# Three cross attentions: the order of transposes, score exponentials and copies between TensorE and ScalarE, and fill matmuls between them

## The chip, the cores and the metric

One NeuronCore of a Trainium2 chip runs the whole program in one launch. The metric is the device time of one execution in microseconds; lower is better. PE is TensorE, ACT ScalarE, DVE VectorE, POOL GpSimd and SP SyncE, as the profile names them.

## The reference, cut to what matters

A decoder of four layers over x of shape (8, 112, 256), each layer a self attention, a cross attention against a context of (8, 375, 192) and a feed-forward part, each with a residual and a layer norm. The change touches three of the four cross attentions, for 16 heads of width 16:

```python
q = x @ Wq + bq                        # (8, 112, 256)
k, v = ctx @ Wk + bk, ctx @ Wv + bv    # (8, 375, 256)
s = q_h @ k_h.T / 4                    # per head, 112 x 375
# L0_xattn: s clipped to +-10000; L1_xattn: s masked
p = softmax(s)
y = concat_h(p @ v_h) @ Wo + bo        # L3_xattn: relu(. @ W1 + b1) @ W2 + b2
x = layernorm(x + y)
```

## The kernel before, in words

Each engine has its own instruction stream, written out by hand; an engine runs its stream strictly in the order written and waits on semaphores that the others raise. Everything is float32. `cross(sub)` exists once per engine and serves three sub-layers, which differ by flags: **clip** (L0_xattn, `sub.clip`, two tile copies on ACT), **mask** (L1_xattn, `sub.mask`) and **mlp** (L3_xattn, `sub.mlp`).

`cross_steps` walks over 8 batches in 4 steps each, g = 0 to 3, four heads to a step. It calls `step(b, g, p, back, more, one, two)` with `back[k]` the batch and group of k steps ago, `more` if a next batch follows, and `one`/`two` if output work of batch b-1 or b-2 is due. Batches 2 to 5 run in a hardware loop, two to a turn; after the last batch 7 or 8 steps drain. In one step PE does:

- `scores` (L1163): four heads of this step, one into each of banks 0 to 3. DVE reads each bank into `c_sc` with a running minimum (L2626 mask, L2629 else); in clip heads 0 and 1 are clipped together (L2607) and then reduced by one instruction (L2609). ACT makes the exponentials of them (`exps`, L1901) into `c_pr`; in clip POOL bounds heads 2 and 3 (L3066).
- `transposes(b, g, p, t)` for t = 0, 1, 2 (L1176): the `c_pr` of two steps ago, 125 context rows at a time, alternately into banks 4 and 5. ACT (`tile`, L1911) or DVE (L2638) copies each to `c_pts`. t=2 uses the bank of t=0, and so waits for that copy.
- `values` (L1190): the product with V for the step before that one, into bank 6 (`OT`).
- a piece of the next batch, all of them through bank 7, `TL`: `q_in` at g=0 (L1136), `keys` at g=1 and g=2 (L1144), `value_rows` of this batch three times, at g=1, 2, 3 (mlp: 2, 3, 3; L1150). ACT copies each out (L1880, L1886, L1892), and the next user of `TL` waits for that copy (`cq_done`, `ck_done`, `cv_done`).
- output work, also through `TL`: `output_rows` (L702) at g=3 for batch b-1, DVE's `output_normed` (L2128, L2129), `output_columns` (L708), DVE's `output_columns` (L2134), `project_out` (L715; mlp: `hidden` L1199 and L1208), DVE's `residual` and `stats`, POOL's root, DVE's `rows_out`, and `rows_t` (L696), which ACT copies to `xT` (`rows_in`, L1712).

`warm(out, n)` is a matmul of 128x128 on n columns of a constant whose result nobody reads; it stands already before a stage and in the drain (`idle`).

## Time and profile before

| | |
|---|---|
| median of 3 runs | 1871.51 us (1869.66 to 1875.09) |
| the profiled execution | 1875.09 us, its span 1873.3 us |
| PE, DVE, ACT, POOL busy | 88%, 50%, 37%, 23% of the span |
| mean granted TensorE clock | 0.938 of 2.4 GHz |
| scores of clip, mask, mlp: first to last | 157.8 to 325.6, 680.1 to 851.6, 1430.2 to 1603.4 us |

The page gives busy times for the whole span. A row of the windows view gives a stretch, its length, for PE, PEld (weight load), DVE, ACT and POOL in this order the busy time and the instructions, then the mean granted clock (1.00 is 2.4 GHz, 0.50 is 1.2 GHz), the share of the DMA engines and GB/s. A row of the timeline gives start, length, engine, line, operation, result and operands, shapes, how many instructions were merged, and in brackets how long the engine sat idle before and what ended that. A matmul in float32 is two instructions here, a transpose one. The end of a matmul is modelled, so the time that a group takes from PE is best read from its start to the start of the next.

### The profile page before, as it was taken

Reading aid. Unit: us, or ns where it says so; the run is one execution under the profiler, and the core shown is the slowest. Engines: PE = TensorE matmul, PEld = TensorE weight load, DVE = VectorE, ACT = ScalarE, POOL = GpSimd, SP = SyncE. Lnnn points to the kernel's source line nnn. Section 1 sums busy time; section 2 is a strip of 40 time slices with the busy share of each in tenths; the row PEclk is TensorE's granted clock in tenths of the full one; section 3 lists DMA queues with packets and bytes.
Section 4 is the critical chain, followed back from the end, with each engine's and each line's share of the span. In section 5 each row is a group of like instructions: output and inputs, shape, how many; then the busy total and the mean of one; then the engine's idle time right before and its main releaser. Section 6 shows DMA issues by size and latency. Waiting matters only on the chain.

```text
span 1873.3 us, 40714 instructions
## 1 busy us (share of the span) xinstructions
PE 1647.7 (88%) x14604; PEld 1314.3 (70%) x14604; DVE 932.9 (50%) x2522; ACT 695.0 (37%) x1618; POOL 426.4 (23%) x683
## 2 busy tenths in 40 slices
PE   7998999899957889997996789985897999899998
PEld 6775676689945657665786556663785777689897
DVE  2555777411125557675211552346344667565765
ACT  2335776132312346551222215541563655311110
POOL 2225676400034411102001433331121011000101
PEclk9999999789978999998898899996998999999999
DMA  9001000289940010000796000001001000023232
GB/s 377 2 1 41 14 13 17 70 310 324 316 142 14 1 35 16 15 8 16 270 311 233 11 30 13 20 8 33 1 1 52 14 13 7 24 71 110 82 121 65
DMA packets 38813, 150.91 MB, mean 81 GB/s; under 512 B 5760, under 2 KB 16640, under 8 KB 27136
## 3 DMA queue, kind: packets, MB, share of 16 engines
q1 hardware_dynamic: 36352, 143.33, 22.3%
q0 software_dynamic: 2304, 5.51, 1.0%
q8 instruction: 96, 1.57, 0.4%
q14 instruction: 61, 0.50, 0.1%
HBM read 129.02 MB, written 19.79 MB: 79 GB/s over the span
## 4 chain that ended last, share of the span: by engine, by line
PE 70%; DVE 11%; issue 6%; DMA 5%; POOL 4%; ACT 3%; SPq 1%; DVEq 0%; ACTq 0%; POOLq 0%
PE bank L1547 6%; PE bank L1176 6%; PE bank L1560 6%; PE bank L1163 4%; PE bank L1503 4%; PE bank L1504 4%; PE bank L1505 4%; PE bank L1144 3%; PE bank L715 3%; PE bank L1150 3%; PE bank L1190 3%; DMA xrow<-slots 2%; PE bank L724 2%; PE bank L816 1%; PE bank L1416 1%
## 5 line engine op out<-in xcount | busy, mean ns | idle before, releaser
L1901 ACT ACTIVATE arena<-big,nm 112x375 f32<-112x375 f32 x384 | 215.4, 603 | 33.0 <-DVE nm L2626 22.2
L1176 PEld LDWEIGHTS bank<-cst,arena 112*125 112x125 f32 x1152 | 150.7, 193 | 66.1 <-issue 31.5
L1176 PE MATMUL bank<-cst,arena 112*125 112x112 f32 x1152 | 169.1, 284 | 7.8 <-ACT big L1911 5.0
L2909 POOL TENSOR_TENSOR mv<-mv,cst 112x1 f32<-112x1 f32 x104 | 23.5, 226 | 642.9 <-DVE mv L2102 642.5
L2026 ACT ACTIVATE htile<-bank,wup 128x128 f32<-128x128 f32 x280 | 79.8, 368 | 182.1 <-PE bank L1547 182.0
L1547 PE MATMUL bank<-xtile,wup 128*128 128x128 f32 x1120 | 134.8, 280 | 0.1
L1547 PEld LDWEIGHTS bank<-xtile,wup 128*128 128x128 f32 x1120 | 131.8, 197 | 0.9 <-DVE xtile L2722 0.8
L1712 ACT COPY xT<-bank 128x224 f32<-128x224 f32 (+1 forms) x96 | 33.3, 347 | 251.0 <-PE bank L696 245.1
L1560 PE MATMUL bank<-wdn,htile 128*128 128x256 f32 x560 | 126.3, 380 | 0.0
L2734 DVE COPY yrow<-bank 128x256 f32<-128x256 f32 x35 | 14.9, 425 | 221.5 <-PE bank L1560 221.5
L696 PE MATMUL bank<-cst,xln 112*128 112x112 f32 x176 | 39.6, 312 | 94.5 <-DVE xln L2108 82.9
L2629 DVE TENSOR_SCALAR_CACHE_REDUCE big<-bank 112x375 f32<-112x375 f32 x192 | 96.2, 544 | 37.2 <-PE bank L1163 35.5
L1560 PEld LDWEIGHTS bank<-wdn,htile 128*128 128x128 f32 x560 | 104.0, 191 | 12.6
L1911 ACT COPY big<-bank 125x448 f32<-125x448 f32 x128 | 67.5, 528 | 112.9 <-PE bank L1176 112.5
L2638 DVE COPY big<-bank 125x448 f32<-125x448 f32 x160 | 95.3, 621 | 26.9 <-PE bank L1176 26.7
L3066 POOL TENSOR_SCALAR arena<-arena,c_lo 112x375 f32<-112x375 f32 x64 | 97.8, 1542 | 41.7 <-ACT c_lo L1905 41.6
L696 PEld LDWEIGHTS bank<-cst,xln 112*128 112x128 f32 x176 | 20.5, 158 | 118.4 <-DVE xln L2108 93.6
L1163 PE MATMUL bank<-big,arena 32*112 32x375 f32 x768 | 97.9, 526 | 6.0 <-POOL arena L3057 1.8
L2062 ACT ACTIVATE tmp<-bank,ffs 128x448 f32<-128x448 f32 x48 | 30.5, 636 | 184.0 <-PE bank L1505 184.0
L3182 POOL DMA_INDIRECT route<-slots,arena x24 | 23.4, 974 | 299.8 <-DMA slots<-yrow 294.4
L689 PE MATMUL bank<-ffs 128*128 128x256 f32 (+1 forms) x274 | 87.9, 472 | 1.9 <-ACT scratch L2038 1.1
L1150 PE MATMUL bank<-wat,ctxb 96*125 96x256 f32 x288 | 79.8, 401 | 3.0 <-DVE res L2141 1.6
(345 smaller groups left out, 3588.4 us busy)
## 6 DMA issues: line engine op xcount, KB each, us to landing
wup<-in_moe_up SPq DMA_DIRECT2D x35, 1028.0 KB, 7.1
wdn<-in_moe_dn SPq DMA_DIRECT2D x35, 1024.0 KB, 6.1
vspace<-in_ring SPq DMA_DIRECT2D x40, 512.0 KB, 4.0
slots<-mlpw SPq DMA_DIRECT2D x11, 1024.0 KB, 24.8
ctxb<-in_ctxT SPq DMA_DIRECT2D x32, 281.2 KB, 3.1
xrow<-slots SPq DMA_DIRECT2D x35, 128.0 KB, 5.2
slots<-yrow SPq DMA_DIRECT2D x35, 128.0 KB, 6.9
wat<-in_pack SPq DMA_DIRECT2D x1, 2464.5 KB, 11.7
```

Of the source, the lines that this page charges most:

```text
L689: pe.matmul(out[:, 0:n], f("rhsT")[:, 0:128], f("rhsT")[:, 0:n], start=True, stop=True)
L1150: mm = pe.matmul(out[0:KT, 0:DM], ctxb[:, p, k, t * KT:(t + 1) * KT], wv[:, k, :], start=(k == 0), stop=(k == 1))
L1163: pe.matmul(bank[j][0:T, 0:S2], c_qm[rows, p, g // 2, g % 2, :], c_kT[rows, p, g // 2, :], start=True, stop=True).then_inc(cs_ready, 1)
L1176: mm = pe.transpose(bank[4 + (3 * g + t) % 2][0:KT, j * T:(j + 1) * T], c_pr[:, g, j, t * KT:(t + 1) * KT], ident[0:T, 0:T])
L1503: pe.matmul(out, weights[0], rows[0], start=start, stop=False)
L1547: mm = pe.matmul(bank[2 + 2 * (g % 2) + m // 4][:, m % 4 * ROWS:(m % 4 + 1) * ROWS], wup[:, g % 3, k * HID + 128 * m:k * HID + 128 * m + 1 ...
L1560: mm = pe.matmul(bank[6 + g % 2][:, 0:DM], htile[:, g % 2, k, :], wdn[:, g % 3, k * DM:(k + 1) * DM], start=(k == 0), stop=(k == 7))
L1901: nc.scalar.activation(c_pr[:, g, j, :], c_sc[:, g % 2, j, :], ACT.Exp, bias=nm[:, p, h:h + 1], scale=-1.0).then_inc(cexp_done, 1)
L2026: ins = nc.scalar.activation(htile[:, g % 2, m, :], bank[2 + 2 * (g % 2) + m // 4][:, m % 4 * ROWS:(m % 4 + 1) * ROWS], func, bias=wup[:, ...
L2629: ins = dve.tensor_scalar(c_sc[:, g % 2, j, :], bank[j][0:T, 0:S2], -CLAMP if sub.clip else LOWEST, CLAMP if sub.clip else -LOWEST, ALU.ma ...
L2638: dve.tensor_copy(c_pts[:, g % 2, t, :], bank[4 + (3 * g + t) % 2][0:KT, 0:4 * T]).then_inc(ct1_done, 1)
L3066: ins = nc.gpsimd.tensor_scalar(c_pr[:, g, j, :], c_pr[:, g, j, :], c_lo[:, p, h:h + 1], 1.0, ALU.max, ALU.min)
```

## The change

It reorders instructions of PE, ACT and DVE inside these steps, and adds fill matmuls on PE; nothing is removed. POOL and SP stay as they are.

- PE: t=0 stands right behind the scores in every step; at g=0, t=1 moves behind `q_in`. t=2 moves behind the piece of `TL` work: at g=1 behind `value_rows`, at g=2 behind `value_rows` (and behind `rows_t` in clip and mask), at g=3 behind `rows_t` and `output_rows`. `values` always follows t=2. `output_columns` of mlp moves from g=0 of batch b to the end of g=3 of the batch before.
- PE: `warm_turns` waits for the copy of t=0 and does one fill of n columns into the bank of t=2. Clip has 512, 512+256 and 512 columns in steps 1, 2, 3, mask 192, 192+256 and 256, mlp 192 in step 2 and 192+256 in step 3.
- ACT: the exponentials of heads 0 and 1 come before `q_in`, `keys` and g=3's `value_rows`, in all three; before, clip did them behind these, mask and mlp did one ahead and one behind.
- DVE: for mlp, `output_columns` becomes the first piece of g=0, and `output_normed` goes ahead of head 3.

```diff
@@ -1177,6 +1177,11 @@
                                           c_pr[:, g, j, t * KT:(t + 1) * KT], ident[0:T, 0:T])
                     mm.then_inc(ct_ready, 1)
 
+                def warm_turns(b, g, p, n):
+
+                    wait_tile(pe, sub, b, g, 0)
+                    warm(bank[4 + (3 * g + 2) % 2], n)
+
                 def values(b, g, p):
                     wait_tile(pe, sub, b, g, sub.act_tiles - 1)
                     wait_tile(pe, sub, b, g, 2)
@@ -1244,20 +1249,17 @@
                             warm(bank[3], 256)
 
                 def step(b, g, p, back, more, one, two):
-
                     if back[0]:
                         scores(b, g, p)
+                    if back[2]:
+                        transposes(*back[2], 0)
                     if g == 0:
-                        if two and sub.mlp:
-                            output_columns(sub, b - 2)
-                        if back[2]:
-                            transposes(*back[2], 0)
-                            transposes(*back[2], 1)
                         if more:
                             pe.wait_ge(cob_done, at(sub, "t1", b - 2, 1))
                             pe.wait_ge(cv_done, at(sub, "c3", b - 1, 3))
                             q_in(b + 1, 1 - p, TL)
                         if back[2]:
+                            transposes(*back[2], 1)
                             transposes(*back[2], 2)
                         if back[3]:
                             values(*back[3])
@@ -1270,8 +1272,6 @@
                                 idle(b, 1)
                             project_out(b - 2)
                     if g == 1:
-                        if back[2]:
-                            transposes(*back[2], 0)
                         if more:
                             pe.wait_ge(cq_done, at(sub, "c1", b + 1, 1))
                             if two and sub.mlp:
@@ -1281,13 +1281,16 @@
                             keys(b + 1, 1 - p, 0, TL)
                         if back[2]:
                             transposes(*back[2], 1)
-                            transposes(*back[2], 2)
+                        if back[0] and back[2] and not sub.mlp:
+                            warm_turns(*back[2], 512 if sub.clip else 192)
                         if back[0] and not sub.mlp:
                             if more:
                                 pe.wait_ge(ck_done, at(sub, "c2", b + 1, 1))
                             else:
                                 y_taken(b - 2)
                             value_rows(b, p, 0, TL)
+                        if back[2]:
+                            transposes(*back[2], 2)
                         if back[3]:
                             values(*back[3])
                         if two and sub.mlp:
@@ -1295,8 +1298,6 @@
                                 pe.wait_ge(ck_done, at(sub, "c2", b + 1, 1))
                             project_out(b - 2)
                     if g == 2:
-                        if back[2]:
-                            transposes(*back[2], 0)
                         if more:
                             if not sub.mlp:
                                 pe.wait_ge(cv_done, at(sub, "c3", b, 1))
@@ -1307,7 +1308,8 @@
                             keys(b + 1, 1 - p, 1, TL)
                         if back[2]:
                             transposes(*back[2], 1)
-                            transposes(*back[2], 2)
+                        if back[0] and back[2]:
+                            warm_turns(*back[2], 512 if sub.clip else 192)
                         if back[0]:
                             if more:
                                 pe.wait_ge(ck_done, at(sub, "c2", b + 1, 2))
@@ -1316,46 +1318,51 @@
                             else:
                                 pe.wait_ge(cv_done, at(sub, "c3", b, 1))
                             value_rows(b, p, 0 if sub.mlp else 1, TL)
-                        if back[3]:
-                            values(*back[3])
                         if two and not sub.mlp:
                             idle(b, 4)
                             if back[0]:
+                                warm_turns(*back[2], 256)
                                 pe.wait_ge(cv_done, at(sub, "c3", b, 2))
                             rows_t(sub, b - 2, p)
+                        if back[2]:
+                            transposes(*back[2], 2)
+                        if back[3]:
+                            values(*back[3])
                     if g == 3:
                         if back[0] and sub.mlp:
                             pe.wait_ge(cv_done, at(sub, "c3", b, 1))
                             value_rows(b, p, 1, TL)
-                        if back[2]:
-                            transposes(*back[2], 0)
-                        if back[0] and not sub.mlp:
+                        elif back[0]:
                             pe.wait_ge(cv_done, at(sub, "c3", b, 2))
                             if two:
                                 pe.wait_ge(xt_done, xt_at(sub, b - 2))
                             value_rows(b, p, 2, TL)
                         if back[2]:
                             transposes(*back[2], 1)
+                        if back[0] and back[2] and sub.mlp:
+                            warm_turns(*back[2], 192)
+                        elif back[0] and back[2]:
+                            warm_turns(*back[2], 512 if sub.clip else 256)
                         if back[0] and sub.mlp:
                             pe.wait_ge(cv_done, at(sub, "c3", b, 2))
                             value_rows(b, p, 2, TL)
-                        if back[2]:
-                            transposes(*back[2], 2)
+                        if back[0] and back[2] and sub.mlp:
+                            warm_turns(*back[2], 256)
                         if (one or two) and back[0]:
                             pe.wait_ge(cv_done, at(sub, "c3", b, 3))
                         if two and sub.mlp:
                             idle(b, 3)
                             rows_t(sub, b - 2, p)
-                        if back[3] and sub.mlp:
-                            values(*back[3])
                         if one:
                             idle(b, 3 if not sub.mlp else 1)
                             if two:
                                 pe.wait_ge(xt_done, xt_at(sub, b - 2))
                             output_rows(sub, b - 1)
-                        if back[3] and not sub.mlp:
+                        if back[2]:
+                            transposes(*back[2], 2)
+                        if back[3]:
                             values(*back[3])
-                        if one and not sub.mlp:
+                        if one:
                             idle(b, 1)
                             output_columns(sub, b - 1)
                     if routing and isinstance(b, int) and b >= B - 2:
@@ -1925,26 +1932,22 @@
                 def step(b, g, p, back, more, one, two):
                     if g == 1 and two and sub.mlp:
                         hidden(b - 2)
-                    if g == 3 and back[0] and sub.mlp:
-                        value_rows(b, p, 1)
                     if back[2]:
                         tile(*back[2], 0)
-                    if back[0] and not sub.clip:
-                        exps(b, g, p, (0,))
+                    if back[0]:
+                        exps(b, g, p, (0, 1))
                     if g == 0 and more:
                         q_in(b + 1, 1 - p, TL)
                     if g in (1, 2) and more:
                         keys(b + 1, 1 - p, g - 1, TL)
-                    if g == 3 and back[0] and not sub.mlp:
-                        value_rows(b, p, 2)
-                    if back[0]:
-                        exps(b, g, p, (0, 1) if sub.clip else (1,))
-                    if g == 3 and back[0] and sub.mlp:
-                        value_rows(b, p, 2)
+                    if g == 3 and back[0]:
+                        value_rows(b, p, 1 if sub.mlp else 2)
                     if back[0]:
                         exps(b, g, p, (2,))
                     if back[2] and sub.act_tiles == 2:
                         tile(*back[2], 1)
+                    if g == 3 and back[0] and sub.mlp:
+                        value_rows(b, p, 2)
                     if g == 1 and back[0] and not sub.mlp:
                         value_rows(b, p, 0)
                     if g == 2 and back[0]:
@@ -2644,7 +2647,7 @@
                 y_at = 1 if sub.mlp else 0
 
                 def step(b, g, p, back, more, one, two):
-                    if two and g == 0 and not sub.mlp:
+                    if two and g == 0:
                         output_columns(sub, b - 2)
                     if two and g == y_at + 1:
                         residual(sub, b - 2, p)
@@ -2652,13 +2655,11 @@
                         output_in(sub, b - 1, cpv_done, at(sub, "c4", b - 1, 4))
                     if back[0]:
                         scores_in(b, g, p, (0, 1))
-                    if two and g == 0 and sub.mlp:
-                        output_columns(sub, b - 2)
                     if two and g == y_at + 2:
                         rows_out(sub, b - 2, p)
                     if back[0]:
                         scores_in(b, g, p, (2,))
-                    if one and g == 3 and not sub.mlp:
+                    if one and g == 3:
                         output_normed(sub, b - 1)
                     if back[0]:
                         scores_in(b, g, p, (3,))
@@ -2666,8 +2667,6 @@
                         tile(*back[2], 1)
                     if back[2]:
                         tile(*back[2], 2)
-                    if one and g == 3 and sub.mlp:
-                        output_normed(sub, b - 1)
                     if two and g == y_at + 1:
                         stats(sub, b - 2, p, 0)
                     if g == 3 and more and sub.mask:
```

## Rows read from the trace of the kernel before

**Rows 1.** The page: busy time of each engine over the whole span.
```profile
PE 1647.7 (88%) x14604; PEld 1314.3 (70%) x14604; DVE 932.9 (50%) x2522; ACT 695.0 (37%) x1618; POOL 426.4 (23%) x683
```

**Rows 2.** Windows: one steady batch of clip, mask, mlp; then mask's whole stage.
```profile
238.49:260.19 21.70, 21.10 (x217) 15.21 (x217) 16.44 (x41) 15.69 (x36) 15.05 (x14) 1.00 0.05 14
736.46:758.27 21.81, 21.47 (x217) 15.27 (x217) 15.74 (x50) 13.46 (x28) 2.89 (x6) 1.00 0.08 20
1513.79:1538.80 25.01, 23.84 (x237) 17.79 (x236) 15.36 (x48) 14.32 (x32) 2.90 (x6) 1.00 0.05 12
680.09:857.26 177.17, 170.16 (x1619) 120.31 (x1619) 122.46 (x415) 103.16 (x216) 23.91 (x44) 0.94 0.06 15
```

**Rows 3.** Timeline of clip's step g=1, all engines.
```profile
243.84 0.90 PE L1163 MATMUL bank<-big,arena 32*112 32x375 f32 x8
...
244.67 0.69 PE L1176 MATMUL bank<-cst,arena 112*125 112x112 f32 x4
...
245.19 1.44 PE L1144 MATMUL bank<-ctxb,wat 96*128 96x375 f32 x4
...
245.87 0.94 DVE L2609 TENSOR_REDUCE nm<-big 112x2 f32<-112x750 f32 x1
...
246.47 1.02 PE L1176 MATMUL bank<-cst,arena 112*125 112x112 f32 x8
...
246.67 0.57 ACT L1886 ACTIVATE big<-bank,wat 128x375 f32<-128x375 f32 x1 [0.75 <-PE bank L1144]
...
247.15 1.59 ACT L1901 ACTIVATE arena<-big,nm 112x375 f32<-112x375 f32 x3
...
247.34 1.09 PE L1150 MATMUL bank<-wat,ctxb 96*125 96x256 f32 x4
...
248.36 0.78 PE L1190 MATMUL bank<-big,vspace 125*32 125x112 f32 x24
...
249.07 0.90 PE L1163 MATMUL bank<-big,arena 32*112 32x375 f32 x8
```

**Rows 4.** Timeline of the same clip batch, g=0 and g=2 to g=3.
```profile
242.79 1.12 PE L715 MATMUL bank<-wat,big 128*112 128x256 f32 x4
...
254.29 0.38 ACT L1892 COPY vspace<-bank 125x256 f32<-125x256 f32 x1
...
254.88 0.41 PE L696 MATMUL bank<-cst,xln 112*128 112x112 f32 x2 [0.50 <-ACT vspace L1892]
...
255.22 1.02 PE L1163 MATMUL bank<-big,arena 32*112 32x375 f32 x8
...
258.43 0.60 PE L702 MATMUL bank<-cst,arena 128*112 128x128 f32 x4
...
258.96 0.78 PE L1190 MATMUL bank<-big,vspace 125*32 125x112 f32 x24
```

**Rows 5.** Timeline of mask's step g=1.
```profile
742.18 0.90 PE L1163 MATMUL bank<-big,arena 32*112 32x375 f32 x8
...
744.16 0.61 ACT L1901 ACTIVATE arena<-big,nm 112x375 f32<-112x375 f32 x1
```

**Rows 6.** Timeline of an mlp batch: q_in, scores of g=1 and g=3.
```profile
1517.04 1.14 PE L1136 MATMUL bank<-xT,wat 128*128 x8 [0.86 <-DVE big L2134]
...
1521.23 0.90 PE L1163 MATMUL bank<-big,arena 32*112 32x375 f32 x8
...
1532.73 0.90 PE L1163 MATMUL bank<-big,arena 32*112 32x375 f32 x8
```

**Rows 7.** Timeline: the three fills ahead of clip's first step.
```profile
155.73 1.47 PE L689 MATMUL bank<-ffs 128*128 128x256 f32 x6
```

**Rows 8.** Timeline and window of mask's cold stretch.
```profile
759.42 1.13 PE L1176 MATMUL bank<-cst,arena 112*125 112x112 f32 x8
...
762.67 2.04 PE L1136 MATMUL bank<-xT,wat 128*128 x8 [2.13 <-DVE big L2134]
...
761.41:768.24 6.83, 5.57 (x40) 4.64 (x40) 3.49 (x11) 2.58 (x6) 1.08 (x2) 0.50 0.01 2
```

## The prediction, made before the changed kernel had run

> **What bounds the kernel now.** I read three views in this order: the page, a table of windows for one steady batch of each changed stage, and the timeline of such a batch on PE, DVE and ACT. The page shows PE busy 1647.7 us of 1873.3, more than any other engine [rows 1]. That is an average over twelve sub-layers, and the change touches three of them, so the question is what ends last inside a cross attention. The windows are one batch of L0_xattn (clip), L1_xattn (mask) and L3_xattn (mlp): 21.70, 21.81 and 25.01 us, with PE busy 21.10, 21.47 and 23.84, DVE and ACT only 13 to 16, and the granted clock 1.00 (2.4 GHz) [rows 2]. Four steps (g=0 to 3) make a batch and eight batches a stage; the first is shorter.
>
> The timeline says why PE is full. In clip's step g=1 the starts of PE's groups are: scores 243.84, transposes t0 244.67, keys 245.19, t1+t2 246.47, value rows 247.34, values 248.36, next scores 249.07 [rows 3]. From start to start: 0.83, 0.52, 1.28, 0.87, 1.02, 0.71, sum 5.23, with no idle entry. So this order hides every answer from ACT and DVE, and tightly: ACT's key copy runs 246.67 to 247.24 and the value rows, which go into the same bank TL, start at 247.34. Only 0.1 us is spare there. Anything that makes ACT's copies later, or adds a matmul, lengthens the step.
>
> **The change, part by part.** PE's matmuls of the reference are all kept. No DMA and nothing of SP or POOL is changed; the context loads fill 5 to 8% of the DMA engines in these windows [rows 2] and stay hidden.
>
> *(a) ACT: both exps(0,1) go ahead of q_in and keys (and, at g=3, of value_rows).* In clip, heads 0 and 1 get their minimum from one reduce that ends 245.87+0.94 = 246.81, which is 2.97 after the scores start [rows 3]. Before, the key copy (ready at 2.83) went first. Now ACT waits for the reduce, then does two exps (three take 1.59, so 0.53 each), then copies the keys: 2.97+0.1+1.06+0.57 = 4.70. TL is free then, not at 3.40. In mask the minimum comes per head, so exp 0 starts at 744.16-742.18 = 1.98 [rows 5] and the key copy ends at 1.98+1.06+0.57 = 3.61.
>
> *(b) PE: t2 goes behind the value rows, and a fill (warm_turns) before them.* Behind the key copy there are now value rows 1.02, a single t2 (a single group takes 0.52) and values 0.71, instead of value rows and values. New step g=1: clip 4.70+1.02+0.52+0.71 = 6.95 (before 5.23). Mask 3.61+2.25 = 5.86 (+0.6). The fill itself: three fills of 256 columns took 1.47 us [rows 7], 0.49 each, so 0.98 for 512, 0.37 for 192. In clip PE reaches it at 0.83+0.52+1.28+0.52 = 3.15 and leaves at 4.13, before 4.70: nothing, hidden under the wait of (a). In mask 3.15+0.37 = 3.52 against 3.61: nothing. Were that wait not there, each fill would cost its full length.
>
> *(c) g=2 (clip, mask).* rows_t needs ACT's copy of the value rows. Before, the values ran in between and hid it almost: rows_t started 0.21 after that copy ended [rows 4]. Now nothing does but a fill of 256. Clip: value rows 4.70, ready about 1.13 later (their group takes 1.09), copied 0.38 to 6.21, rows_t 0.21 later, and its 0.34 (254.88 to 255.22), t2 0.52, values 0.71: 7.99, before 6.15 (249.07 to 255.22). Mask the same from 3.61: 6.90.
>
> *(d) g=3.* Before, ACT copied the last value rows ahead of the exps. Now clip: reduce 2.97, two exps to 4.13, copy to 4.51, output_rows about 4.6 (before 258.43-255.22 = 3.21 [rows 4]), then t2 and values between it and output_columns. output_rows to values is 0.53, and from the values to the next scores, output_columns included, 1.23 [rows 4]: 4.60+0.53+0.52+1.23 = 6.88, before 4.97. DVE normalises under t2 and the values. Late next is its scores_in(3), about 6.7, still ahead of the next scores. Mask: 1.98+0.15+1.06+0.37, output_rows 3.65: 5.95.
>
> *(e) g=0 (clip, mask).* project_out waits for q_in's copy, now about 2.97+0.1+1.06+0.60 = 4.73, then takes 243.84-242.79 = 1.05 [rows 3, 4]: 5.80, before 243.84-238.49 = 5.35 [rows 2, 3]. In mask the copy is done at 3.8, when PE is not yet there (4.3, DVE's late tiles holding q_in until about 1.8): 5.4, about as before.
>
> *(f) mlp.* output_columns moves from behind the scores of g=0 to the end of g=3, and DVE takes it first. Before, q_in waited 0.86 for it and started 1517.04-1513.79 = 3.25 into a step of 7.44 [rows 2, 6]. Now q_in can start at about 1.75 (DVE's two late tile copies, then 0.39): with one transpose group more behind it (0.43), 7.44-1.50+0.43 = 6.37: -1.1. g=1: the same pieces, 0. g=2: as (b) in mask, +0.6. g=3 (before 6.07 [rows 2, 6]): value rows t=2 wait for ACT's copy of t=1, now behind two exps: 2.0+0.1+1.06+0.37, 3.5. Then 1.13 and 0.37 for their own copy: rows_t at 5.2, ACT's rows_in to 6.1, output_rows 6.25, and t2, values, output_columns all behind that: 6.25+0.53+0.52+1.23 = 8.5: +2.4. The fills of 192 and 256 lie in these waits.
>
> **The sum.** Batch lengths: clip 5.80+6.95+7.99+6.88 = 27.6 against 21.7, +5.9. Mask 5.4+5.86+6.90+5.95 = 24.1 against 21.8, +2.3. Mlp -1.1+0+0.6+2.4 = +1.9. Six full batches of each: 61. The first and last batches have only some of these terms; in the last no keys are made, so the fill is partly bare: I estimate 8, 4 and 4. Total +77. Cold stretches of the clock in these stages (below) may vanish or come: I take 2 off. The profiled execution is 1875.1 (span 1873.3), so 1950; the median of the three runs is 3.6 lower: **1947 us**.
>
> **Bounds.** The dear unknown is ACT's queue. Below: if the copies stayed as early as now, (a) to (d) shrink to the bare fills, 45 us in all (R1). I take the waits and not this, as rows 3 leave 0.1 us for two exps of 0.53. Above: the waits also cool the clock (R3), at most 3 us for each.
>
> **Rivals.**
> *R1, only the fills cost.* If ACT's copies are not on the path, PE pays its added columns: clip 3x512+256 = 1792, mask 896, mlp 640 a batch, 3328 in all, at 0.49 per 256 [rows 7]: 6.4 us, by 8 batches 51, less 6 for mlp's g=0: about 1915. Against it: the 0.1 us of spare in rows 3.
> *R2, faster: the clock.* The fills keep PE at 2.4 GHz. The dearest stage in this is mask: over its 177.17 us the mean clock is 0.94 [rows 2], which is 21 us at half the full clock, at most half of them lost: 10. With mlp's q_in wait (6) and a few in clip that gives about 1853. It decides only if the fills fit waits that exist already; a clip batch has 21.70-21.10 = 0.60 us idle, and its fills take 3.4. In the steady batches the clock has nothing to give back.
> *R3, much slower: the clock falls in the new waits.* In mask, t0+t1 at 759.42 and then 2.13 of waiting put the clock at 1.2 GHz; q_in then took 2.04 [rows 8] instead of 1.14 [rows 6]. The cold stretch was 6.83 us long [rows 8], of which at most half is lost, about 3. In the new g=3 of mlp PE has from 5.0 to 7.3 only transposes and waits. Before, in g=0 of mlp, such a stretch of 2.0 us left the clock at 1.00 [rows 2, 6]. If it falls once a batch there and in clip's g=3, 14 to 21 times by 3 us: 1990 to 2010; in one stage only, 1968.
> The Trainium skill bears on R3 ("TensorE: Matmul & The Clock Gate", Part 4, PE-mode transpose): a transpose does not count as busy time for the clock as a matmul does. By that rule t2, output_rows and rows_t are as good as idle, and the time would be R3's; the steady batches of before, a quarter transposes, stayed at 1.00.
> *R4, no change within 0.3%* (what a measurement of this kernel can tell from nothing): the waits would have to be offset by chance.
>
> **How the numbers follow.** Forecast 0.68 (own range 1925 to 1972), R1 0.10, R2 0.06, R3 0.13, R4 0.03. From R1 to half of R3 is 1908 to 1985, about 0.85. Faster 0.06, same 0.03, slower 0.91.
>
> **What would show it.** Right: in clip g=1 the key copy stands behind two exps, PE idles before the value rows until "ACT big L1886" (now no entry), scores to scores 6.9; rows_t 6.4 and output_rows 4.6 after their scores; a clip batch 27 to 28 us, mask 24, mlp 26 to 27; DVE and ACT busy times unchanged. Wrong: a batch near 25 in clip with the value rows unheld (R1); clock under 0.95 in the steady windows (R3); a clip batch under 22 (R2). The largest single risk is clip, which carries over half of the sum.

## The result and the profile after

| | median us | runs | ratio to before, 95% interval |
|---|---|---|---|
| before | 1870.59 | 4 (1867.31 to 1875.09) | |
| changed | 1947.64 | 4 (1945.11 to 1952.02) | 1.0409 [1.0381, 1.0437] |

The changed kernel is 4.1% slower. Its profiled execution took 1949.32 us (span 1947.5, mean granted clock 0.942), against 1875.09: 74.2 more. Line numbers behind L1176 are shifted: exps L1908, the q_in, key and value-row copies L1887, L1893 and L1899, `tile` L1918 on ACT and L2641 on DVE, the clip reduce L2612, `values` L1195.

The page of the changed kernel answers to [rows 1]: PE carries 166 instructions and 52 us more, while DVE and ACT do what they did.

```profile
PE 1699.9 (87%) x14770; PEld 1340.0 (69%) x14770; DVE 935.3 (48%) x2522; ACT 693.1 (36%) x1618; POOL 427.2 (22%) x683
```

Windows of the changed kernel, a steady batch of clip, mask and mlp, then mask's whole stage, answering to [rows 2]:

```profile
231.37:258.33 26.96, 24.48 (x225) 16.30 (x225) 16.80 (x43) 15.85 (x36) 15.15 (x14) 1.00 0.04 13
785.12:809.26 24.14, 23.30 (x225) 16.42 (x225) 15.72 (x50) 13.14 (x28) 2.90 (x6) 1.00 0.06 16
1551.99:1578.77 26.78, 25.61 (x244) 18.74 (x243) 14.88 (x49) 14.10 (x32) 2.90 (x6) 1.00 0.04 12
723.08:911.24 188.16, 174.76 (x1621) 122.91 (x1621) 120.37 (x405) 99.11 (x211) 20.84 (x41) 0.97 0.05 12
```

In clip PE's busy time rose by 3.38 (24.48 - 21.10), the fills, and the batch by 5.26 (26.96 - 21.70): with all the padding PE still stands idle 2.48 us a batch, where it was 0.60. The clock is 1.00 in all three, as before, so the steady batches did not grow by a lower clock.

Timeline of the changed kernel, clip's step g=1, PE, DVE and ACT, answering to [rows 3]:

```profile
237.06 0.90 PE L1163 MATMUL bank<-big,arena 32*112 32x375 f32 x8
...
238.41 1.44 PE L1144 MATMUL bank<-ctxb,wat 96*128 96x375 f32 x4
...
239.09 0.93 DVE L2612 TENSOR_REDUCE nm<-big 112x2 f32<-112x750 f32 x1
...
240.06 1.10 ACT L1908 ACTIVATE arena<-big,nm 112x375 f32<-112x375 f32 x2 [0.91 <-DVE nm L2612]
240.11 1.04 PE L689 MATMUL bank<-ffs 128*128 128x512 f32 x2
...
241.07 0.55 ACT L1893 ACTIVATE big<-bank,wat 128x375 f32<-128x375 f32 x1
...
241.67 1.13 PE L1150 MATMUL bank<-wat,ctxb 96*125 96x256 f32 x4 [0.52 <-ACT big L1893]
...
242.64 0.59 PE L1176 MATMUL bank<-cst,arena 112*125 112x112 f32 x4
...
243.16 0.79 PE L1195 MATMUL bank<-big,vspace 125*32 125x112 f32 x24
...
243.87 0.90 PE L1163 MATMUL bank<-big,arena 32*112 32x375 f32 x8
```

This is the mechanism in clip's g=1. The keys come 1.35 after the scores, as before. ACT idles 0.91 until DVE's reduce, makes two exponentials, and only then copies the keys, which have long been ready: the copy ends 241.62 - 237.06 = 4.56 into the step, before 3.40. The value rows go into the same bank, so PE waits, with a fill inside the wait and 0.52 of idle behind it; before, that entry wasn't there. Behind the value rows a single t2 has been added (242.64 to 243.16). The step is 6.81 long, before 5.23.

The same batch, g=2 and g=3, PE alone, answering to [rows 4]:

```profile
250.26 0.39 PE L696 MATMUL bank<-cst,xln 112*128 112x112 f32 x2 [0.21 <-ACT vspace L1899]
...
251.73 0.90 PE L1163 MATMUL bank<-big,arena 32*112 32x375 f32 x8
...
256.14 0.65 PE L702 MATMUL bank<-cst,arena 128*112 128x128 f32 x4 [0.72 <-ACT vspace L1899]
256.63 0.59 PE L1176 MATMUL bank<-cst,arena 112*125 112x112 f32 x4
257.15 0.78 PE L1195 MATMUL bank<-big,vspace 125*32 125x112 f32 x24
257.86 0.41 PE L708 MATMUL bank<-cst,arena 112*128 112x112 f32 x2
258.33 0.90 PE L1163 MATMUL bank<-big,arena 32*112 32x375 f32 x4
```

`rows_t` starts 6.39 after its scores (243.87) and `output_rows` 4.41 after its own (251.73); behind it the two groups that the change put there, t2 and values, run in the open.

Last, mlp's step g=3 of the changed kernel, PE and ACT:

```profile
1570.47 0.90 PE L1163 MATMUL bank<-big,arena 32*112 32x375 f32 x8
...
1573.88 1.13 PE L1150 MATMUL bank<-wat,ctxb 96*125 96x256 f32 x4 [0.24 <-ACT vspace L1899]
...
1575.65 0.38 PE L696 MATMUL bank<-cst,xln 112*128 112x112 f32 x2 [0.21 <-ACT vspace L1899]
...
1576.17 0.35 ACT L1719 COPY xT<-bank 128x224 f32 x1 [0.75 <-PE bank L696]
...
1576.64 0.65 PE L702 MATMUL bank<-cst,arena 128*112 128x128 f32 x4 [0.61 <-ACT xT L1719]
```

The chain copy, value rows, copy, rows_t, rows_in, output_rows reaches `output_rows` 6.17 into the step, and 2.13 more follow.

Step lengths, from the starts of the scores, in one steady batch of each stage (before, then changed; the numbers for before are those of [rows 2] to [rows 6] where they stand there; b=4 of clip, b=3 of mask and b=4 of mlp before, b=3 of each after):

| | g=0 | g=1 | g=2 | g=3 | first to last scores |
|---|---|---|---|---|---|
| clip | 5.35, 5.69 | 5.23, 6.81 | 6.15, 7.86 | 4.97, 6.60 | 167.8, 212.8 |
| mask | 5.72, 5.89 | 5.23, 5.80 | 5.57, 6.85 | 5.29, 5.61 | 171.5, 188.2 |
| mlp | 7.44, 6.41 | 6.27, 6.27 | 5.23, 5.80 | 6.07, 8.30 | 173.2, 187.2 |

Mlp's b=4 has the longest g=0 of its steady batches. In b=3 before it is 6.95, so from the same batch to the same batch mlp's g=0 fell by 0.54, and not by 1.03.

The stages grew by 45.0, 16.6 and 14.0: 75.7 together, against 74.2 for the execution. Nothing of note changed elsewhere.

### The profile page after: what moved, and what is told of

Read it like the earlier page. It is cut to its first block, busy times and chain, and to the rows that moved or that the text cites. A ratio compares the mean times of both kernels' runs of the same rounds, so it can differ in the third digit from the quotient of the medians.

```text
span 1947.5 us, 41123 instructions
## 1 busy us (share of the span) xinstructions
PE 1699.9 (87%) x14770; PEld 1340.0 (69%) x14770; DVE 935.3 (48%) x2522; ACT 693.1 (36%) x1618; POOL 427.2 (22%) x683
## 3 DMA queue, kind: packets, MB, share of 16 engines
q0 software_dynamic: 2304, 5.51, 1.0%
q8 instruction: 97, 1.59, 0.3%
## 4 chain that ended last, share of the span: by engine, by line
PE 67%; DVE 11%; issue 8%; ACT 5%; DMA 5%; POOL 4%; SPq 1%; DVEq 0%; ACTq 0%; POOLq 0%
PE bank L1554 6%; PE bank L1567 5%; PE bank L1176 5%; PE bank L1163 4%; PE bank L1510 4%; PE bank L1511 4%; PE bank L1512 4%; PE bank L1195 3%; PE bank L1150 3%; PE bank L715 3%; DMA xrow<-slots 2%; PE bank L724 2%; PE bank L689 2%; PE bank L1144 2%; ACT arena L1908 2%
## 5 line engine op out<-in xcount | busy, mean ns | idle before, releaser
L1908 ACT ACTIVATE arena<-big,nm 112x375 f32<-112x375 f32 x384 | 218.8, 604 | 88.7 <-DVE nm L2612 30.9
L1176 PEld LDWEIGHTS bank<-cst,arena 112*125 112x125 f32 x1152 | 156.6, 193 | 73.9 <-issue 42.6
L1176 PE MATMUL bank<-cst,arena 112*125 112x112 f32 x1152 | 178.9, 285 | 6.3 <-ACT big L1918 3.8
L689 PE MATMUL bank<-ffs 128*128 128x256 f32 (+2 forms) x440 | 145.2, 454 | 2.8 <-ACT big L1918 1.2
L2641 DVE COPY big<-bank 125x448 f32<-125x448 f32 x160 | 96.2, 621 | 93.8 <-PE bank L1176 93.5
L1918 ACT COPY big<-bank 125x448 f32<-125x448 f32 x128 | 67.6, 530 | 155.4 <-PE bank L1176 155.4
L696 PEld LDWEIGHTS bank<-cst,xln 112*128 112x128 f32 x176 | 20.7, 160 | 127.2 <-DVE xln L2111 96.2
L689 PEld LDWEIGHTS bank<-ffs 128*128 128x128 f32 x440 | 87.1, 216 | 18.3 <-issue 4.6
```

What stands on the lines that cost most here:

```text
L689: pe.matmul(out[:, 0:n], f("rhsT")[:, 0:128], f("rhsT")[:, 0:n], start=True, stop=True)
L1176: mm = pe.transpose(bank[4 + (3 * g + t) % 2][0:KT, j * T:(j + 1) * T], c_pr[:, g, j, t * KT:(t + 1) * KT], ident[0:T, 0:T])
L1908: nc.scalar.activation(c_pr[:, g, j, :], c_sc[:, g % 2, j, :], ACT.Exp, bias=nm[:, p, h:h + 1], scale=-1.0).then_inc(cexp_done, 1)
L2641: dve.tensor_copy(c_pts[:, g % 2, t, :], bank[4 + (3 * g + t) % 2][0:KT, 0:4 * T]).then_inc(ct1_done, 1)
```

## The experiments

All were timed in rounds with the kernel before (median 1870.5 to 1872.8 in the three groups of runs). The three parts of the change are ACT's order, PE's order and the fills.

| run | median us | ratio to before [95%] |
|---|---|---|
| e1, changed, ACT's order of before | 1917.09 | 1.0242 [1.0207, 1.0277] |
| e2, before, ACT's new order | 1924.5 | 1.0287 [1.0234, 1.0340] |
| e3, changed without fills | 1968.37 | 1.0517 [1.0482, 1.0552] |
| e4, before with fills | 1904.34 | 1.0165 [1.0117, 1.0213] |
| e5, before, PE's new order | 1924.06 | 1.0261 [1.0223, 1.0298] |
| e6, before, two moves | 1869.1 | 0.9978 [0.9957, 0.9999] |
| e7, before, three moves | 1865.29 | 0.9957 [0.9937, 0.9978] |
| e8, changed, clip's fills doubled | 1948.71 | 1.0403 [1.0368, 1.0438] |
| e9, before, ACT's order and fills | 1925.72 | 1.0289 [1.0255, 1.0324] |
| e10, changed, ACT as before in clip's last two batches | 1940.85 | 1.0377 [1.0347, 1.0408] |
| e11, changed again, beside e10 | 1946.36 | 1.0399 [1.0362, 1.0436] |

### ACT's order, taken back and alone (e1, e2)

e1 is the changed kernel with ACT's `step` of before; e2 is the kernel before with ACT's `step` of the changed one, so its edit is this, and e1's is its reverse:

```diff
-                    if back[0] and not sub.clip:
-                        exps(b, g, p, (0,))
+                    if back[0]:
+                        exps(b, g, p, (0, 1))
                     if g == 0 and more:
                         q_in(b + 1, 1 - p, TL)
                     if g in (1, 2) and more:
                         keys(b + 1, 1 - p, g - 1, TL)
...
-                    if back[0]:
-                        exps(b, g, p, (0, 1) if sub.clip else (1,))
```

> The changed kernel with ACT's order of before (q_in and keys copied ahead of the two exponentials in clip, one exponential ahead of them in mask and mlp, value rows early at g=3); PE's order, the fills and DVE stay changed. Theory A (late copies hold PE): in a clip batch the value rows start about 0.7 us earlier in g=1, because now the fill and not the key copy ends last; g=2 and g=3 gain 0.5 to 0.7 each, g=0 0.3: 2.2 a batch, in mask and mlp 0.3 to 0.4; in all about -20, 1928 us. R1 (only the fills cost): ACT's order is nothing to PE, so the time stays at 1948. R3 (the clock): no change of the steady batches either, time at 1948 within 5.

> The kernel before with the changed ACT order alone; PE and DVE as before, no fills. Theory A: the key copy of clip ends 4.6 us after the scores instead of 3.4, and the value rows, which stand behind t1+t2 at 3.5, wait 1.1; g=2 +0.5, g=3 +1.3, g=0 +0.3: a clip batch 3.2 us longer (24.9). In mask only g=3 +0.4. In mlp value rows t=2 of g=3 wait: +0.8. Sum over 7 batches each 31: 1902 us. R1: 1871, since no fill is in it. R3: 1871 or a little above.

e1 took 1917.1, 30 under the changed kernel and not 20. Its steady clip batch is 24.1 (5.18, 6.03, 7.29, 5.61); mask's went from 24.1 to 23.5, mlp's stayed at 26.8. A clip batch gave back 2.7 to 2.9, where 2.2 was expected. So by stage, in the profiled executions, ACT's order is worth 19.4, 4.0 and -0.5 us: clip's affair. The two profiled executions differ by 24 in all and the medians by 30; e1's profiled one was the slowest of its four, and no profile shows the rest.

e2 gave the expected clip batch (25.1 to 25.6; 24.9 was expected), but 1924.5 and not 1902. The missed terms are mainly in two places. In mlp's g=3 the value rows wait 1.45 behind the two exps, and the step is 7.7 to 8.9 long, where 6.07 + 0.8 = 6.87 was expected; the longer ones have a stretch at 1.2 GHz. And clip's first batch is 22.5, with 10.2 us of cold clock, against 16.5. Timeline of e2, clip's g=1, PE and ACT:

```profile
234.00 0.90 PE L1163 MATMUL bank<-big,arena 32*112 32x375 f32 x8
...
237.00 1.11 ACT L1901 ACTIVATE arena<-big,nm 112x375 f32<-112x375 f32 x2 [0.92 <-DVE nm L2605]
238.01 0.55 ACT L1886 ACTIVATE big<-bank,wat 128x375 f32<-128x375 f32 x1
...
238.62 1.13 PE L1150 MATMUL bank<-wat,ctxb 96*125 96x256 f32 x4 [0.96 <-ACT big L1886]
```

With nothing else changed the key copy ends 4.56 into the step, exactly as in the changed kernel, and PE idles 0.96. That is step (a) by itself, and it makes the step 6.39 long, 1.16 more than before.

### The fills, taken out, added alone, doubled (e3, e4, e8)

```diff
 e3                 def warm_turns(b, g, p, n):
-                    wait_tile(pe, sub, b, g, 0)
-                    warm(bank[4 + (3 * g + 2) % 2], n)
+                    pass
 e8                 def warm_turns(b, g, p, n):
                     wait_tile(pe, sub, b, g, 0)
                     warm(bank[4 + (3 * g + 2) % 2], n)
+                    if sub.clip:
+                        warm(bank[4 + (3 * g + 2) % 2], n)
```

e4 is the kernel before with the same fills, of the same widths, each between t1 and t2 (g=2's two fills both there). Of its edit g=1 stands here:

```diff
                         if back[2]:
                             transposes(*back[2], 1)
+                        if back[0] and back[2] and not sub.mlp:
+                            warm_turns(*back[2], 512 if sub.clip else 192)
+                        if back[2]:
                             transposes(*back[2], 2)
```

> The changed kernel without the fills, everything else changed. Theory A: the fills lie inside the waits for ACT's copies, so the steady batches keep their lengths (26.9, 24.1, 26.7) and only the last batch of clip and mask, where no key copy is awaited, gets shorter by 1 to 3: 1944 us. R1: all 3328 columns a batch are paid, so 1948-51 = 1897. R3 in its other form, the fills hold the clock up: granted clock falls in the waits of the steady batches, each cold stretch costs up to 3 us, 1960 to 2000.

> The kernel before with the fills alone, the same numbers of columns a step as in the change, between t1 and t2; nothing is reordered. Here PE has no wait to hide them. Theory A and R1 agree: each fill costs nearly its length, clip 3.0 to 3.4 us a batch, mask 1.5 to 1.7, mlp 1.1 to 1.2, in all 40 to 50: 1911 to 1921 us. If the fills gave clock back (R2), less than that: under 1895, with a granted clock of 1.00 through the whole of each stage.

> The changed kernel with every fill of clip done twice (1792 columns more a batch). If the fills lie in the waits, as theory A says: by the changed kernel's steps the value rows of g=1 move from 4.61 to about 4.85, g=2 grows by 0.3 to 0.4, g=3 by nothing, the last batch by up to 2: 1950 to 1956 us, a clip batch 27.6. If a fill costs its length (R1): 3.0 a batch, 24 in all, 1972 us. A colder or warmer clock in clip's first and last two batches may shift this by 5 either way.

e3 is the study's surprise: without the fills the changed kernel is 20.7 us slower, 1968.4, at a mean clock of 0.915. Windows of e3, one batch of clip and one of mlp:

```profile
235.02:264.67 29.65, 25.63 (x217) 18.49 (x217) 16.98 (x43) 15.96 (x37) 15.11 (x14) 0.83 0.05 12
1568.23:1598.87 30.64, 28.42 (x237) 21.08 (x236) 15.10 (x49) 14.21 (x32) 2.89 (x6) 0.83 0.04 11
```

Both read 1.00 with the fills. A clip batch of e3 in which the clock stayed up (b=2):

```profile
208.11:235.02 26.91, 21.31 (x217) 15.16 (x217) 16.66 (x41) 15.85 (x36) 15.12 (x14) 1.00 0.04 12
```

Timeline of e3, PE at the end of an mlp batch, and the window of the cold stretch:

```profile
1590.37 1.04 PE L1150 MATMUL bank<-wat,ctxb 96*125 96x256 f32 x4
1591.24 0.59 PE L1176 MATMUL bank<-cst,arena 112*125 112x112 f32 x4
1592.42 1.13 PE L1150 MATMUL bank<-wat,ctxb 96*125 96x256 f32 x4 [0.58 <-ACT vspace L1898]
1594.19 0.38 PE L696 MATMUL bank<-cst,xln 112*128 112x112 f32 x2 [0.65 <-ACT vspace L1898]
1595.18 1.10 PE L702 MATMUL bank<-cst,arena 128*112 128x128 f32 x4 [0.61 <-ACT xT L1718]
1596.07 1.02 PE L1176 MATMUL bank<-cst,arena 112*125 112x112 f32 x4
```

```profile
1594.68:1604.92 10.24, 9.74 (x65) 7.67 (x65) 5.19 (x16) 4.08 (x9) 0.91 (x2) 0.50 0.11 31
```

The clock fell to 1.2 GHz amid the waits of g=3 (0.58, 0.65 and 0.61, with transposes around them), and came back 10.24 us later. The mlp batches b=3 to 5 took 30.4 to 30.7 each, against 26.7 to 27.1. A mask batch of e3 waits as long (0.33, 0.38, 0.39, 0.65 and 0.66), but spread over 20 us with real matmuls between, and kept its clock at 1.00 and its 24.1 us.

Where e3's clock stayed up, its batches are as long as with the fills: clip's b=2 takes 26.91 in both, mask's b=3 24.13 against 24.14. So at the same clock the fills in the waits cost nothing in mask either; all that their removal changed is the clock. The three stages grew by 7.5, 3.7 and 12.7 us over the changed kernel's.

e4 shows the fills' other face: where no wait covers them they cost nearly their length. Clip's g=1 went from 5.23 to 6.04, so 0.81 for a fill of 512, mask's from 5.23 to 5.51, 0.28 for 192. In all +34 (+24 to +43 in its four executions), where R1, at 0.49 for each 256 columns, had 51 for the same fills (its 1915 takes off 6 for mlp's g=0, which e4 leaves as it was).

e8 lengthened the fills until nothing was left of the wait. Timeline of e8, clip's g=1, PE:

```profile
239.82 0.90 PE L1163 MATMUL bank<-big,arena 32*112 32x375 f32 x8
...
242.87 1.90 PE L689 MATMUL bank<-ffs 128*128 128x512 f32 x4
244.61 1.03 PE L1150 MATMUL bank<-wat,ctxb 96*125 96x256 f32 x4
...
246.70 0.58 PE L1163 MATMUL bank<-big,arena 32*112 32x375 f32 x4
```

The idle entry is gone, the step is 6.88 against 6.81, and the time is 1948.7: the same, and even less than the 1950 to 1956 that were expected. Some 2.1 us of added matmuls a batch moved next to nothing (27.07 against 26.96), so the fills of clip aren't on the changed kernel's path; for mask e3 shows the same. R1 falls.

### PE's order alone, and ACT's order with the fills (e5, e9)

e5 is the kernel before with PE's `step` of the changed one and no fills, so that t2 stands behind the value rows, rows_t and output_rows. It has the waits from PE's side alone. e9 is e2 with e4's fills.

> The kernel before with the changed order of PE alone: t2 behind the TL work, values last, output_columns of mlp at the end of g=3; no fills, ACT and DVE as before. Theory A with what the earlier runs showed: the value rows start when the key copy is done (3.46 after the scores), and a single t2 stands behind them: g=1 5.63 instead of 5.23; g=2 is set by the copy of the value rows, behind which rows_t, t2 and values now stand, 7.3 in clip, 6.7 in mask; g=3 about as before in clip and mask. Clip batch 23.2, mask 23.1, mlp 27.5 to 28: 1908 us at a full clock. If waits without fills cool PE in mlp as they did in the run without fills (g=0 and g=3 of a batch 2 to 4 us longer), 1920 to 1935. If PE's order costs nothing by itself: 1871.

> The kernel before with the changed ACT order and with the fills between t1 and t2 (PE's and DVE's order as before): the cell that is missing between ACT alone (1924.5) and fills alone (1904.3). Theory A: in clip the fills lie inside the 1.0 us that PE waits for ACT already, so a clip batch stays at 25.3 to 25.6; mask and mlp, where ACT makes PE wait little, pay 1.1 and 0.4 a batch: 12 in all; what the clock lost in mlp's g=3 with ACT alone (three falls) comes back, 5 to 10. Result 1920 to 1930 us. If fills and waits simply added (no hiding): 1924 + 34 = 1958.

Windows of e5, two clip batches in a row:

```profile
219.50:242.62 23.12, 21.37 (x218) 15.26 (x217) 16.75 (x41) 15.75 (x37) 15.09 (x14) 1.00 0.06 15
242.62:267.34 24.72, 22.91 (x216) 16.47 (x216) 16.66 (x41) 15.73 (x37) 15.08 (x14) 0.93 0.04 12
```

A batch at full clock takes 23.1 (23.2 expected), but each second one has a stretch at 1.2 GHz and takes 24.7; mlp's take 27.9 to 30.7. So PE's order without the fills is +52, in part waits and in part clock.

e9 holds the clock at 1.00 in mlp, each g=3 now 7.67 long where e2 had 7.7 to 8.9, and yet the total is e2's: 1925.7 against 1924.5. By stage, from first to last scores, the fills gave back 3.5 us in mlp and took 4.0 in mask and 2.8 in clip; mask's g=2, where ACT's order leaves no wait for them, went from 5.72 to 6.28.

By the medians, added to the kernel before, ACT's order costs 54 us, PE's order 52, the fills 34; all three (with DVE's small moves) cost 77, not 140. ACT's order with the fills costs 53; PE's order with the fills (e1, DVE's moves included) 47; both orders without the fills (e3) 98. So the two orders nearly add, 54 and 52 against 98, and at full clock clip's g=1 shows it step by step: 1.16 from ACT's order (e2) and 0.43 from PE's (e5, 5.66 long) make 1.59, and the changed kernel has 1.58. What doesn't add is the fills: a cost of 34 in the full PE stream of before, about nothing on ACT's order alone (54 to 53), a gain of 5 on PE's alone (52 to 47), and a gain of 21 where both orders make waits (98 to 77).

### Clip's last two batches (e10, e11)

In clip's b=6, 38.27 long against 28.18, DVE does the next sub-layer's routing ahead of its score work. e10 gives those two batches ACT's order of before; e11 is the changed kernel once more beside it.

```diff
-                    if back[0]:
+                    late = sub.clip and isinstance(b, int) and b >= B - 2
+                    if back[0] and not late:
                         exps(b, g, p, (0, 1))
...
+                    if back[0] and late:
+                        exps(b, g, p, (0, 1))
```

> The changed kernel, with ACT's order of before in batches 6 and 7 of clip alone. There DVE does the routing of the feed-forward part ahead of the scores, the reduce of heads 0 and 1 ends 4.7 us after the scores instead of 3.0, and PE idled 2.28 and 2.40 us for the copies behind those exponentials. If that, as I now read it, is the term my estimate of 8 for the first and last batches lacked, batch 6 shrinks from 38.3 us to 32 or 33 and the kernel to about 1941, 5 to 8 below the changed one. If batch 6 is long for another reason (a cold clock that comes anyway, instruction loading), it stays above 36 and the time within 2 of the changed kernel.

> The changed kernel once more, on the chip and in the rounds of the one before it, as its yardstick: 1947.6 within 3 us, steady batches of 26.9, 24.1 and 26.7 us, batch 6 of clip 36 to 39.

Windows of b=6 in e10, then in e11:

```profile
314.03:345.35 31.32, 27.35 (x246) 19.78 (x245) 20.80 (x67) 16.52 (x38) 15.12 (x14) 0.95 0.00 1
```

```profile
310.47:347.94 37.47, 32.50 (x246) 22.46 (x245) 21.50 (x67) 16.75 (x38) 15.12 (x14) 0.82 0.00 1
```

b=6 is 6.2 shorter, and the medians differ by 5.5, as expected, though their intervals overlap. But this does not separate queue from clock: e1 has the same order there as e10 and 35.10 us, with two cold stretches of 6.83 like e11, where e10 has one of 3.41. Between e1 and e11, alike in clock, the order is worth 2.4. How the 6.2 splits stays open. The longest waits of PE there are 2.28 and 2.40 in the changed kernel; the one of 2.28 is in e11 too and in neither e1 nor e10 (changed kernel, timeline, PE, b=6):

```profile
335.67 1.13 PE L1150 MATMUL bank<-wat,ctxb 96*125 96x256 f32 x4 [2.28 <-ACT big L1893]
...
346.45 0.32 PE L702 MATMUL bank<-cst,arena 128*112 128x128 f32 x1 [2.40 <-ACT vspace L1899]
```

### The other way: shorten the waits that were there (e6, e7)

If copies that PE waits for should go first, the kernel before has room. e6 takes from the change only DVE's `output_columns` at the head of mlp's g=0, and puts ACT's value-row copy of g=2 ahead of its second tile; e7 also puts DVE's head 3 ahead of `output_normed`.

```diff
 DVE
-                    if two and g == 0 and not sub.mlp:
+                    if two and g == 0:
                         output_columns(sub, b - 2)
...
-                    if two and g == 0 and sub.mlp:
-                        output_columns(sub, b - 2)
...
 e7 alone
-                    if one and g == 3 and not sub.mlp:
-                        output_normed(sub, b - 1)
                     if back[0]:
                         scores_in(b, g, p, (3,))
+                    if one and g == 3 and not sub.mlp:
+                        output_normed(sub, b - 1)
 ACT
+                    if g == 2 and back[0]:
+                        value_rows(b, p, 0 if sub.mlp else 1)
                     if back[2] and sub.act_tiles == 2:
                         tile(*back[2], 1)
                     if g == 1 and back[0] and not sub.mlp:
                         value_rows(b, p, 0)
-                    if g == 2 and back[0]:
-                        value_rows(b, p, 0 if sub.mlp else 1)
```

> Not the change but what its study points to, on the kernel before: DVE does output_columns of mlp first in g=0, and ACT copies g=2's value rows in clip ahead of its second tile. Theory A (PE waits are few, each visible): q_in of mlp starts at 2.4 instead of 3.25 into g=0, -0.86 a batch; rows_t of clip starts 0.5 earlier, -0.5 a batch: 1862 us, 8 below. If such waits are covered by something else that is late next: 1870.

> As the two moves, and DVE reads head 3 of g=3 in clip and mask ahead of output_normed. The next scores then wait no more for that head (scores of g=0 take 0.83 instead of 1.2 to 1.4) and mask's q_in comes 0.6 earlier; output_columns comes at most 0.1 later. Theory A: another -0.3 a batch in clip and -0.6 in mask, 1857 us. Rival: output_normed is late next and output_columns takes the gain back: as the two moves, 1862.

Windows of e7, a batch of clip, mask and mlp:

```profile
219.13:240.54 21.41, 20.96 (x217) 15.04 (x217) 17.09 (x41) 15.91 (x38) 15.06 (x14) 1.00 0.06 16
731.26:752.55 21.29, 20.94 (x217) 15.06 (x217) 15.88 (x50) 13.24 (x28) 2.90 (x6) 1.00 0.07 18
1474.04:1497.84 23.80, 23.47 (x237) 17.52 (x237) 15.31 (x48) 14.42 (x32) 2.90 (x6) 1.00 0.05 13
```

The steps shrank where they should: clip's g=2 from 6.15 to 5.71, mlp's g=0 from 6.95 to 6.23, mask's g=0 from 5.71 to 5.19. The medians moved by less than expected, 1869.1 (1862 expected) and 1865.3 (1857 expected). e7's interval excludes no change: it is 0.43% faster than before, and the fastest kernel of the study. Its profiled execution, 1861.8, is 13 under the one of before, its median 6.5 under: half of that gap is that the profiled execution of before was 3.3 above its median, the other half that e7's was 3.5 under its own. In the profiled executions the three stages are 5.4 shorter in e6 and 12.1 in e7; e7's part includes less time at 1.2 GHz, and how much of it no run separates.

## Why the prediction was right, and where its terms missed

The forecast was 1947, the median 1947.64. The mechanism is the predicted one; that the sum came within 1 us is luck, since its terms erred both ways. The sizes of its steps are these:

- *(a)* The key copy was to end 4.70 into clip's g=1 and ends 4.56. e2 shows it alone. The two exps held the copy back 1.01 (240.06 to 241.07), not 1.06, and began 3.00 into the step, not 3.07.
- *(b)* 6.95 predicted, 6.81 measured (mask 5.86, 5.80). The fills were to cost nothing and did (e8). Their size was off: a fill of 512 made the step 0.81 longer alone (e4), where 0.98 was put. The 1.47 of [rows 7] is a length with its modelled end, and not the time to the next start, by which the other groups of PE were measured. Under the wait it made no difference.
- *(c)* 7.99 predicted, 7.86 measured, rows_t 6.39 after its scores (6.4). Mask 6.90 and 6.85.
- *(d)* Clip 6.88 predicted, 6.60 measured, output_rows at 4.41 and not 4.6. Mask 5.95 and 5.61.
- *(e)* Clip 5.80 predicted, 5.69 measured; mask 5.4 predicted, 5.89 measured. Mask's g=0 was mis-sized: I had it fall by 0.3 and it rose by 0.2.
- *(f)* Mlp 6.37, 6.27, +0.6, 8.5 predicted; 6.41, 6.27, 5.80, 8.30 measured. The gain in g=0 was mis-sized all the same: -1.1 was put, and it is -0.54 in b=3 (6.95 to 6.41) and -0.66 in b=4 (7.45 to 6.79), the batch of [rows 6]; the growth of g=3 was 2.2, where 2.4 was put.

**The batches and the edges.** From the same b to the same b, the steady batches b=2 to 5 grew by 4.8 to 5.3 in clip (predicted 5.9), by 2.3 to 2.7 in mask (2.3; b=4 by 3.6) and by 2.0 to 2.3 in mlp (1.9). The sum over the six full batches was to be 61, and is 65.6, because b=6 took 10.1, 5.3 and 2.3 and not a steady batch's share; the mis-sized term is that "six full batches" are not alike. The first and last batches were to add 8, 4 and 4, and added 10.7, -1.9 and 1.2. That mask's last batch came out 3.0 shorter was no term of the sum, which took 2 off for the clock in all: before, a cold stretch of 13.65 us began there, which this execution of the changed kernel lacks. So 77 was right as a sum of terms that erred both ways, by up to 6.

**The rivals.** R1 fails in e8: double the fills, and nothing moves. R2's gain is seen in mask alone (mean clock 0.94 to 0.97 over the stage [rows 2], which the last batch accounts for), is too small to matter, and isn't shown to be the fills' doing: in e8 and e10, whose mask part is the changed kernel's, that batch has 10.24 and 6.83 us at 1.2 GHz again and is 22.5 and 21.8 long, against 19.3. R3 was held off in the steady batches, and by the fills. In clip's first and last two batches it came in part: the stage has 27.3 us at 1.2 GHz in the profiled execution of the changed kernel and 13.7 in e11's, where before it had 6.8, and the forecast took the clock as 2 us of gain. On its size: I put at most 3 us on each fall, and e3 lost 3.6 to 3.9 in each of three mlp batches. My argument against R3, that a stretch of 2.0 us in g=0 had left the clock up, was not good enough by itself; in e3 the same kind of stretch, with more waits in it and in g=3, brought the clock down. What I had costed at nothing (the fills in the waits) was worth 20 us. The forecast missed that role and would have been 20 too low for the same kernel without them.

In e3 the clock fell amid transposes and waits, once in each of the mlp batches b=2 to 6. The Trainium skill's rule ("TensorE: Matmul & The Clock Gate", Part 4, PE-mode transpose) that a transpose doesn't count as busy for the clock in the way of a matmul agrees with that, though no run here separates the transposes from the waits; the steady batches of before, with a quarter of PE's time and more in transposes among real matmuls, stayed at 1.00.

## What to carry to other kernels

On an engine that runs its stream in order, ask of every instruction moved forward what it waits for, and then who waits for the ones now behind it: here two exponentials that wait for a reduce were put ahead of a copy that was ready, and the engine that was the bound paid. Fill matmuls cost nearly their full length in a full stream, nothing in a wait that exists anyway, and in such a wait they can keep the clock; so measure them with and without before judging them. The costs of the two orders nearly added up (54 and 52, together 98); that of the fills changed its sign with the waits around them (+34 in the full stream, -21 in the one with both orders).

## What the runs showed of the hardware

- Two fills of 512 columns in a row take 0.87 each from start to start (e8, 242.87 to 244.61). Put into a full stream (e4), one of 512 made the step 0.81 longer and one of 192 0.28.
- An mlp batch took 14% longer (30.64 against 26.78) for want of three fills, about 1 us of matmuls: with them the granted clock was 1.00, without them 0.83 over the batch (e3).
- Time at 1.2 GHz cost far less than half of itself in this stream: from first to last scores of the three stages, e3 has 120.8 us of it and the changed kernel 37.6, 83.2 less, and the stages differ by 23.8 us.
- Where the clock falls differs between executions of one kernel: clip's first batch is 22.77 long in one execution of the changed kernel, with 6.83 at 1.2 GHz, and 20.31 in another with none (e11).
